# Transposes of a two-layer decoder issued as plain fp32 products with the identity

## The chip, the cores and the metric

One core of one Trainium2 chip. The metric is the device time of one execution in microseconds (us), the median of three runs; lower is better.

## The reference

Two decoder layers on x of 8 x 256 x 256 (sample, token, feature) and a context of 8 x 77 x 192, all in fp32. Every block ends in a residual sum and a layer norm. Cut to its last lines, with the cross attention as the block that holds most of the transposes:

```python
def _L0_xattn_ref(x, context, Wq, Wk, Wv, Wo, bo):      # 16 heads of 64, 77 keys
    ...
    scores = jnp.einsum('bqhd,bkhd->bhqk', q, k) * scale
    attn = jax.nn.softmax(scores, axis=-1)
    out = jnp.einsum('bhqk,bkhd->bqhd', attn, v).reshape(B, Nq, h * dh)
    return out @ Wo + bo
...
x = _layernorm(x + _L0_attn_ref(...))    # projections, convolution of 4 taps, gates
x = _layernorm(x + _L0_xattn_ref(...))   # cross attention
x = _layernorm(x + _L0_ffn_ref(...))     # shared network and 8 experts, top 2
x = _layernorm(x + _L1_attn_ref(...))    # self attention, 16 heads of 16
x = _layernorm(x + _L1_xattn_ref(...))   # cross attention
x = _layernorm(x + _L1_ffn_ref(...))     # attention over all 2048 tokens' masks, 5 register tokens
```

## The kernel before

The residual x stays in SBUF as 16 tiles of 128 tokens x 256 features. The eight samples are split over two streams of four, and each engine runs the generators of both streams in turn, one piece of each at a time, in a fixed order of instructions. A stream owns four of the eight PSUM banks and its own working tiles, so every product waits until VectorE, ScalarE or GpSimd has drained the banks that it writes. TensorE multiplies big weights as three fp32r products (`mm3`: high and low halves) and the attention's scores and weighted values as single fp32 products. The helper `tp` puts the transpose of a tile of up to 128x128 into PSUM; it serves the input of every projection (`turn_x`), the heads before and after attention (`turn_heads`, `turn_out`, `project_out`) and the softmax of the cross attention (`turn_p`). The stages follow one another: layer 0's two attentions to about 620 us, the expert network to about 1150 us, layer 1's two attentions to about 1800 us, then its last block.

Of the kernel before, what the change touches and what calls it, by code (L numbers as in the profile page):

```python
# [77 lines left out]
def part(t, pl, name, c=None):  # L78
    a, n = pl[name]
    v = t[:, a:a + n]  # L80
    return v if c is None else v.rearrange("p (c n) -> p c n", c=c)
# [37 lines left out]
def program(nc, x_in, ctx_in, w0_in, w0f_in, wu_in, wr_in, w1_in, w1f_in, const_in, out, keep):  # L119
    es = ExitStack()  # L120
    with es:
# [18 lines left out]
        ident, ones = part(cst, PC, "ident"), part(cst, PC, "ones")  # L140
# [133 lines left out]
        for st in streams:  # L274
            i, bs = st.i, st.batches
# [207 lines left out]
        @block.tensor  # L483
        def _(pe):
            def tp(o, i, n=128):
                return pe.transpose(o, i, ident[0:n, 0:n])  # L486

            def turn_x(st, b, sig):
                bk = bank(st, 0)
                for c in range(2):  # L490
                    for j in range(2):
                        t = tp(bk[:, c * 256 + j * 128:c * 256 + (j + 1) * 128], x[:, 2 * b + j, c * 128:(c + 1) * 128])
                t.then_inc(sig.up(b, "xT"), 1)
# [44 lines left out]
            def xattn(st, b, L):  # L538
# [54 lines left out]
                def turn_p(g):  # L593
                    i, a = g // 2, 4 * (g % 2)
                    for hh in range(4):
                        for j in range(2):
                            m = tp(st.ps[0:CK, 256 * hh + 128 * j:256 * hh + 128 * j + 128], v.Pf[2 * i + j][:, CK * (a + hh):CK * (a + hh + 1)])
                    m.then_inc(sig.up(b, f"t{g}"), 1)
# [129 lines left out]
            def turn_heads(st, o, v, h0, step):  # L728
                for c in range(4):
                    for j in range(2):  # L730
                        m = tp(o[:, c * 256 + j * 128:c * 256 + (j + 1) * 128], v.QK[:, j, h0 + 4 * c:h0 + 4 * c + 4, :].rearrange("p h n -> p (h n)"))
                m.then_inc(step, 1)
# [1080 lines left out]
```

## Time and profile before

| | |
|---|---|
| time, median of 3 runs | 2188.76 us (2171.11 to 2194.2) |
| the profiled execution's own time | 2193.69 us |
| its span in the trace | 2191.7 us |
| TensorE products (PE) | 1787.6 us busy, 82% of the span, 13024 records |
| TensorE weight loads (PEld) | 1439.5 us busy, 66%, 13024 records |
| VectorE, ScalarE, GpSimd | 918.1, 690.1, 432.8 us busy |
| granted TensorE clock, mean | 0.839 of full speed |

Part 2 of the page cuts the span in 40 equal slices of 55 us; a digit is the busy share of a slice, or the granted clock of TensorE, in tenths (9 is 90% or more):

```profile
PE   6686886886869999999788869858868865988978
PEld 5475775675657888888657646745755754565665
DVE  3354453443434333333534352444434535255252
...
PEclk9898987898679999999859789989989986577575
```

```text
span 2191.7 us, 29840 instructions
## 1 busy us (share of the span) xinstructions
PE 1787.6 (82%) x13024; PEld 1439.5 (66%) x13024; DVE 918.1 (42%) x1710; ACT 690.1 (31%) x830; POOL 432.8 (20%) x371
## 2 busy tenths in 40 slices
PE   6686886886869999999788869858868865988978
PEld 5475775675657888888657646745755754565665
DVE  3354453443434333333534352444434535255252
ACT  3443342423322233232233314413414321322322
POOL 1220110200123354443301231130230231000000
PEclk9898987898679999999859789989989986577575
DMA  4000000000040000000000000000000001000000
GB/s 179 1 1 1 1 1 1 1 1 1 1 173 15 15 30 29 15 15 1 1 1 1 2 28 1 1 29 1 1 29 1 1 29 58 30 28 22 1 11 10
DMA packets 8625, 42.10 MB, mean 19 GB/s; under 512 B 1072, under 2 KB 3376, under 8 KB 7472
## 3 DMA queue, kind: packets, MB, share of 16 engines
q1 hardware_dynamic: 8496, 40.21, 4.9%
q8 instruction: 102, 1.67, 0.3%
q14 instruction: 27, 0.22, 0.0%
HBM read 31.82 MB, written 8.39 MB: 18 GB/s over the span
## 4 chain that ended last, share of the span: by engine, by line
PE 67%; DVE 22%; ACT 5%; issue 3%; POOL 2%; DMA 1%; SPq 0%; POOLq 0%; DVEq 0%; ACTq 0%
PE ps L93 13%; PE ps L94 12%; PE ps L95 12%; PE ps L762 8%; DVE m L1169 7%; PE ps L486 7%; PE ps L754 4%; DVE m L1158 4%; PE ps L604 4%; DVE sm L1169 3%; PE ps L548 3%; PE ps L554 3%; DVE m L1166 3%; ACT m L897 2%; DVE r L1158 1%
## 5 line engine op out<-in xcount | busy, mean ns | idle before, releaser
L897 ACT ACTIVATE m<-ps 128x1024 f32<-128x1024 f32 (+6 forms) x296 | 220.7, 761 | 637.7 <-PE ps L95 264.1
L486 PE MATMUL ps<-cst,m 128*128 128x128 f32 (+2 forms) x1136 | 187.3, 323 | 121.7 <-POOL m L1621 52.7
L486 PEld LDWEIGHTS ps<-cst,m 128*128 128x128 f32 (+2 forms) x1136 | 155.2, 174 | 163.5 <-POOL m L1621 57.4
L1591 POOL TENSOR_SCALAR sm<-sm 128x2 f32<-128x2 f32 x40 | 10.0, 250 | 1044.3 <-DVE sm L1185 1044.3
L762 PE MATMUL ps<-m 32*128 32x256 f32 x1024 | 194.8, 552 | 3.1 <-ACT m L1066 2.8
L1158 DVE TENSOR_TENSOR m<-m,ps 128x1024 f32<-128x1024 f32 (+1 forms) x64 | 71.6, 1119 | 268.1 <-PE ps L95 191.9
L1158 DVE TENSOR_TENSOR r<-ps,r 128x512 fp32r<-128x512 f32 x120 | 82.0, 690 | 239.8 <-ACT r L897 239.6
L762 PEld LDWEIGHTS ps<-m 32*128 32x128 f32 x1024 | 129.9, 267 | 67.1 <-issue 32.4
L1066 ACT ACTIVATE m<-ps 128x1024 f32<-128x1024 f32 x128 | 130.0, 1023 | 139.1 <-PE ps L762 138.6
L1656 POOL TENSOR_TENSOR r<-m,r 128x1024 fp32r<-128x1024 f32 x48 | 115.3, 2403 | 265.9 <-ACT r L897 265.9
L93 PE MATMUL ps<-r,w0h 128*128 128x256 f32 x448 | 134.5, 300 | 37.9 <-DVE r L1158 37.6
L1169 DVE TENSOR_REDUCE m<-ps 128x8 f32<-128x2048 f32 (+1 forms) x72 | 152.1, 2167 | 25.4 <-PE ps L741 13.0
L93 PE MATMUL ps<-xTall,uw 128*128 128x512 f32 x384 | 153.6, 400 | 10.2 <-DVE xres L1158 8.7
L94 PE MATMUL ps<-xTall,uw 128*128 128x512 f32 x384 | 152.5, 397 | 0.0
L95 PE MATMUL ps<-xTall,uw 128*128 128x512 f32 x384 | 152.1, 396 | 0.0
L897 ACT ACTIVATE r<-ps 128x512 fp32r<-128x512 f32 x120 | 70.7, 597 | 235.8 <-PE ps L486 215.1
L1392 DVE COPY m<-ps 128x256 f32<-128x256 f32 x64 | 27.2, 425 | 280.3 <-PE ps L754 280.3
L94 PE MATMUL ps<-r,w0h 128*128 128x256 f32 x448 | 132.3, 295 | 0.0
L95 PE MATMUL ps<-r,w0l 128*128 128x256 f32 x448 | 132.1, 295 | 0.0
L741 PE MATMUL ps<-m 32*128 32x256 f32 x1024 | 96.5, 504 | 40.3 <-DVE m L1169 38.9
L897 ACT ACTIVATE r<-m 128x1024 fp32r<-128x1024 f32 x64 | 67.9, 1060 | 180.8 <-DVE m L1158 156.2
L93 PEld LDWEIGHTS ps<-r,w0h 128*128 128x128 f32 x448 | 91.9, 205 | 42.1 <-DVE r L1158 40.7
(172 smaller groups left out, 3928.4 us busy)
## 6 DMA issues: line engine op xcount, KB each, us to landing
raw<-wu_dram SPq DMA_DIRECT2D x12, 768.0 KB, 4.2
keep_dram<-m SPq DMA_DIRECT2D x8, 768.0 KB, 3.3
m<-keep_dram SPq DMA_DIRECT2D x8, 768.0 KB, 4.9
w1raw<-w_dram SPq DMA_DIRECT2D x1, 3840.0 KB, 14.6
w0raw<-w_dram SPq DMA_DIRECT2D x3, 1024.0 KB, 19.1
w1f<-w1f_dram SPq DMA_DIRECT2D x1, 2048.0 KB, 18.9
out_dram<-xres SPq DMA_DIRECT2D x16, 128.0 KB, 1.8
xres<-x_dram SPq DMA_DIRECT2D x1, 1536.0 KB, 12.7
```

Of the source, the lines that this page charges most:

```text
L93: pe.matmul(o, l[0], r[0], start=start, stop=False)
L94: pe.matmul(o, l[0], r[1], start=False, stop=False)
L95: return pe.matmul(o, l[1], r[0], start=False, stop=stop)
L486: return pe.transpose(o, i, ident[0:n, 0:n])
L604: m = pe.matmul(bank(st, 2 + g % 2)[r:r + 64, 256 * (hh // 2):256 * (hh // 2) + 256], v.V[:, 64 * h:64 * h + 64], v.PT[g % 2][:, 256 * hh: ...
L741: m = pe.matmul(bank(st, a)[:, 256 * j:256 * j + 256], v.qT[r:r + 32, c, 128 * j:128 * j + 128], v.kT[r:r + 32, c, :], start=True, stop=True)
L762: m = pe.matmul(bank(st, a)[:, 256 * k:256 * k + 256], v.kT[r:r + 32, u // 2, 128 * k:128 * k + 128], v.qT[r:r + 32, u // 2, :], start=Tru ...
L897: return act.activation(o, i, ACT.Copy)
L1066: act.activation(v.P[u % 3], pair(st, 0), ACT.Exp, scale=0.25).then_inc(sig.up(b, f"e{u}"), 1)
L1158: return dve.tensor_tensor(o, a, b_, op)
L1169: return dve.tensor_reduce(o, i, AX.X, op, **kw)
L1656: pool.tensor_tensor(st.r[2][:, 1024:2048], hf, st.r[2][:, 0:1024].bitcast(F32), ALU.subtract).then_inc(st.moe_pool.up(n, k, "lo"), 1)
```

## The change

The helper `tp` calls the plain product in place of the transpose. The operands, their order and the identity tile stay the same; every caller goes through it.

```diff
         @block.tensor
         def _(pe):
             def tp(o, i, n=128):
-                return pe.transpose(o, i, ident[0:n, 0:n])
+                return pe.matmul(o, i, ident[0:n, 0:n], start=True, stop=True)
```

## Rows read from the trace of the kernel before

**Rows 1.** Groups of TensorE products, shapes apart: names, shapes, count, busy, mean, idle before.

```profile
L486 PE MATMUL ps<-cst,m 128*77 128x128 f32 x512 | 98.5, 356 | 52.7 <-POOL m L1621 52.7
L486 PE MATMUL ps<-cst,m 128*128 128x128 f32 x592 | 85.9, 301 | 68.9 <-DVE m L1517 27.5 <-DVE m L1162 17.5 <-DVE m L1169 12.0
...
L588 PE MATMUL ps<-m 128*128 128x154 f32 x512 | 70.6, 295 | 0.4
...
L486 PE MATMUL ps<-cst,xres 128*128 128x128 f32 x192 | 35.8, 334 | 80.5 <-issue 36.6 <-DVE xres L1163 28.4 <-DVE xTall L1158 9.3
```

**Rows 2.** The page's chain that ended last, by line.

```profile
PE ps L93 13%; PE ps L94 12%; PE ps L95 12%; PE ps L762 8%; DVE m L1169 7%; PE ps L486 7%; PE ps L754 4%; DVE m L1158 4%; PE ps L604 4%; DVE sm L1169 3%; PE ps L548 3%; PE ps L554 3%; DVE m L1166 3%; ACT m L897 2%; DVE r L1158 1%
```

**Rows 3.** Timeline of TensorE in a cross attention: start us, us, instructions.

```profile
404.82 7.56 PE L588 MATMUL ps<-m 128*128 128x154 f32 x54
...
430.13 1.99 PE L486 MATMUL ps<-cst,m 128*77 128x128 f32 x8
...
437.93 1.10 PE L486 MATMUL ps<-cst,m 128*77 128x128 f32 x8
```

## The prediction

> TensorE bounds the kernel where the change acts: most of the chain that ended last is its work, and 7% of the span there, about 153 us, is the transposes' own line, L486 [rows 2].
>
> A transpose is one record per call: 512 of 128x77, 592 of 128x128 and 192 on the residual, 220 us busy together [rows 1]. A plain fp32 product is not: the scores at L588 are issued 4 units x 4 products x 8 samples x 2 layers = 256 times and leave 512 records, so each runs as two passes [rows 1]. Operands stay as they are, data stationary and identity moving, so the change adds one more weight load and product to every transpose and removes nothing.
>
> One pass costs about the same either way: 54 records of L588 over 154 columns took 7.56 us, 140 ns each; eight transposes over 128 columns took 1.10 us, 138 ns each, or 1.99 us, 249 ns each, earlier in the same stage [rows 3]. [...] On the chain that is the 7% share, about 130 to 150 us [rows 2]; the rest falls into waits for other engines. A part may come back: the transposes that take 249 ns run at a slow clock, and more product work between waits may raise it sooner. Brought to 138 ns, the 128x77 group would save (192 - 138) x 512, about 28 us [rows 1, 3]. Net, 125 us.
>
> It ends not slower if the second pass hides behind the first's latency and the denser stream keeps the clock up through attention, where the low clock costs more than the transposes do: about 2180 us.
>
> I predict 2315 us, 8 times in 10 between 2250 and 2375, with chances of 0.02 for faster by over 1%, 0.04 for within 1% and 0.94 for slower by over 1%.

## The result and the profile after

The changed kernel takes 2240.19 us (2233.22 to 2242.79), against 2191.48 us for the kernel before, measured again beside it: 49 us more, a ratio of 1.0249 with a 95% interval of 1.0173 to 1.0325. The time lies just under the range that was forecast. The profiled execution took 2242.79 us, with a span of 2240.8 us.

Page of the kernel after, busy time and the slices of products and clock:

```profile
PE 1891.9 (84%) x14352; PEld 1565.3 (70%) x14352; DVE 919.2 (41%) x1710; ACT 693.7 (31%) x830; POOL 433.0 (19%) x371
...
PE   6686886987788999999799688879869857998988
...
PEclk8898998998988999999869899989989987667586
```

There are 14352 - 13024 = 1328 more products and as many more weight loads, one of each for every transpose. The other engines have the same work as before. TensorE's busy time rose by only 104 us while the span rose by 49: its idle time, span less busy time, fell by 55 us, from 404 (2191.7 - 1787.6) to 349 (2240.8 - 1891.9). Its mean granted clock went from 0.839 to 0.871.

Groups of TensorE products of the kernel after, shapes apart, as in [rows 1], with the products that follow the softmax turns (L604) added:

```profile
L486 PE MATMUL ps<-cst,m 128*128 128x128 f32 x1184 | 147.4, 283 | 49.3 <-DVE m L1517 27.5 <-DVE m L1162 11.4 <-DVE m L1169 5.8
L486 PE MATMUL ps<-cst,m 128*77 128x128 f32 x1024 | 141.4, 299 | 42.4 <-POOL m L1621 42.4
...
L588 PE MATMUL ps<-m 128*128 128x154 f32 x512 | 70.6, 295 | 0.4
L604 PE MATMUL ps<-m 77*64 77x256 f32 x512 | 65.8, 389 | 0.0
L486 PE MATMUL ps<-cst,xres 128*128 128x128 f32 x384 | 64.9, 331 | 73.5 <-issue 33.8 <-DVE xres L1163 27.4 <-DVE xTall L1158 6.8
...
L486 PE MATMUL ps<-cst,m 8*128 8x8 f32 x64 | 7.8, 252 | 0.0
```

The same L604 group in the kernel before, and the smallest group of transposes there:

```profile
L604 PE MATMUL ps<-m 77*64 77x256 f32 x512 | 81.8, 461 | 0.0
...
L486 PE MATMUL ps<-cst,m 8*128 8x8 f32 x32 | 3.2, 207 | 0.1
```

Each L486 group has twice the records, and the three big ones are busy for less than twice as long: the 128x77 ones, the softmax turns, went from 98.5 to 141.4 us. All transposes together went from 223 to 362 us, 138 more. TensorE's other products, which the diff does not touch, took 34 us less (1564 before, 1530 after), L604 16 us of it: its mean fell from 461 to 389 ns, and in the stretch below the granted clock was 1.00 in place of 0.50. The span adds up from these: 138 - 34 - 55 of idle time is 49 us.

Timeline of TensorE in the same cross attention as [rows 3], kernel after:

```profile
426.34 3.83 PE L486 MATMUL ps<-cst,m 128*77 128x128 f32 x32 [1.53 <-POOL m L1621]
430.10 1.08 PE L604 MATMUL ps<-m 77*64 77x256 f32 x8
431.12 1.97 PE L486 MATMUL ps<-cst,m 128*77 128x128 f32 x16
433.02 1.08 PE L604 MATMUL ps<-m 77*64 77x256 f32 x8
```

The kernel before:

```profile
424.40 1.98 PE L604 MATMUL ps<-m 77*64 77x256 f32 x8
426.30 1.99 PE L486 MATMUL ps<-cst,m 128*77 128x128 f32 x8
428.22 1.98 PE L604 MATMUL ps<-m 77*64 77x256 f32 x8
430.13 1.99 PE L486 MATMUL ps<-cst,m 128*77 128x128 f32 x8
```

Eight turns of two passes take 1.97 us after, at a granted clock of 1.00 (431.1 to 433.1 us); eight turns of one pass took 1.99 us before, at 0.50 (430.1 to 432.2 us). The second pass is free here, and the L604 products between the turns take 1.08 us in place of 1.98.

The chain that ended last by line, more digits than the page, kernel before and then kernel after:

```profile
by line: PE ps L93 12.8%; PE ps L94 12.1%; PE ps L95 12.1%; PE ps L762 8.0%; DVE m L1169 6.7%; PE ps L486 6.6%; PE ps L754 4.3%; DVE m L1158 4.1%; PE ps L604 3.6%; issue 3.3%; DVE sm L1169 3.0%; PE ps L548 2.6%; PE ps L554 2.6%; DVE m L1166
```

```profile
by line: PE ps L93 12.3%; PE ps L486 11.9%; PE ps L94 11.7%; PE ps L95 11.6%; PE ps L762 7.7%; DVE m L1169 6.2%; PE ps L754 4.3%; DVE m L1158 4.2%; issue 3.0%; DVE sm L1169 2.9%; PE ps L604 2.8%; PE ps L554 2.5%; PE ps L548 2.5%; DVE m L116
```

L486 has 6.6% of 2191.7 us, 145 us, before and 11.9% of 2240.8 us, 267 us, after: 122 us more. The span grew by 49, so the rest of the chain became 73 us shorter, L604 from 79 to 63 us and L93 to L95 from 811 to 798 us among it. Not all of that is TensorE's. Added up piece by piece, its other lines are 31 us of the 73, and pieces of VectorE and ScalarE about 40 us, which are no longer on the chain. The same by engine, before and then after:

```profile
PE 67%; DVE 22%; ACT 5%; issue 3%; POOL 2%; DMA 1%; SPq 0%; POOLq 0%; DVEq 0%; ACTq 0%
```

```profile
PE 69%; DVE 21%; ACT 4%; issue 3%; POOL 2%; DMA 1%; SPq 0%; POOLq 0%; DVEq 0%; ACTq 0%
```

By stage (columns: length, busy time and records of PE, PEld, DVE, ACT, POOL, then granted clock, DMA share, GB/s): layer 0, the expert network, layer 1's two attentions, the last block. Kernel before:

```profile
110.00:615.00 505.00, 389.75 (x2656) 336.60 (x2654) 223.20 (x432) 180.96 (x226) 60.31 (x72) 0.84 0.00 1
615.00:1056.00 441.00, 420.89 (x2375) 369.81 (x2376) 162.22 (x328) 131.76 (x134) 173.36 (x68) 0.96 0.10 36
1056.00:1790.00 734.00, 589.80 (x4275) 452.31 (x4274) 325.04 (x540) 236.31 (x307) 150.06 (x173) 0.86 0.02 7
1790.00:2191.00 401.00, 319.53 (x3282) 221.04 (x3280) 168.35 (x337) 101.23 (x119) 25.36 (x39) 0.66 0.07 26
```

Kernel after, the last two cut where the same work ends (the last turn of the residual starts at 1790.7 before and 1823.6 after):

```profile
110.00:615.00 505.00, 400.03 (x2958) 358.04 (x2956) 223.70 (x433) 181.76 (x227) 60.44 (x72) 0.90 0.01 4
615.00:1056.00 441.00, 425.30 (x2399) 375.35 (x2400) 162.04 (x327) 130.87 (x133) 173.37 (x68) 0.97 0.09 33
1056.00:1823.00 767.00, 648.45 (x4916) 519.26 (x4915) 325.27 (x540) 237.44 (x307) 150.14 (x173) 0.89 0.02 7
1823.00:2240.00 417.00, 348.00 (x3618) 249.86 (x3616) 168.77 (x337) 103.10 (x119) 25.39 (x39) 0.71 0.07 25
```

The expert network's up-products start at 631.1 before and 629.7 after and end at 1056.1 in both: layer 0 paid for its second passes in full. In these two traces the whole difference lies behind it, 33 us in layer 1's attentions and 16 us in the last block. From 110 to 615 us the transposes were busy 60.1 us before and 89.6 after, all of TensorE 389.8 and 400.0: so the transposes took 30 us more, TensorE's other products 19 us less, and TensorE idled 10 us less.

### The profile page after: what moved, and what is told of

Read it like the earlier page. It is cut to its first block, busy times and chain, and to the rows that moved or that the text cites. A ratio compares the mean times of both kernels' runs of the same rounds, so it can differ in the third digit from the quotient of the medians.

```text
span 2240.8 us, 32496 instructions
## 1 busy us (share of the span) xinstructions
PE 1891.9 (84%) x14352; PEld 1565.3 (70%) x14352; DVE 919.2 (41%) x1710; ACT 693.7 (31%) x830; POOL 433.0 (19%) x371
## 4 chain that ended last, share of the span: by engine, by line
PE 69%; DVE 21%; ACT 4%; issue 3%; POOL 2%; DMA 1%; SPq 0%; POOLq 0%; DVEq 0%; ACTq 0%
PE ps L93 12%; PE ps L486 12%; PE ps L94 12%; PE ps L95 12%; PE ps L762 8%; DVE m L1169 6%; PE ps L754 4%; DVE m L1158 4%; DVE sm L1169 3%; PE ps L604 3%; PE ps L554 3%; PE ps L548 3%; DVE m L1166 2%; DVE r L1158 1%; ACT m L897 1%
## 5 line engine op out<-in xcount | busy, mean ns | idle before, releaser
L486 PE MATMUL ps<-cst,m 128*128 128x128 f32 (+2 forms) x2272 | 296.3, 289 | 91.7 <-POOL m L1621 42.4
L486 PEld LDWEIGHTS ps<-cst,m 128*128 128x128 f32 (+2 forms) x2272 | 273.7, 181 | 123.5 <-POOL m L1621 46.9
L93 PE MATMUL ps<-xTall,uw 128*128 128x512 f32 x384 | 153.4, 400 | 9.5 <-DVE xres L1158 8.0
L93 PE MATMUL ps<-r,w0h 128*128 128x256 f32 x448 | 132.8, 296 | 33.1 <-DVE r L1158 33.1
L95 PE MATMUL ps<-xTall,uw 128*128 128x512 f32 x384 | 152.2, 396 | 0.0
L95 PE MATMUL ps<-r,w0l 128*128 128x256 f32 x448 | 130.2, 291 | 0.0
L486 PE MATMUL ps<-cst,xres 128*128 128x128 f32 x384 | 64.9, 331 | 73.5 <-issue 33.8
```

The lines of the kernel that those rows point to most:

```text
L93: pe.matmul(o, l[0], r[0], start=start, stop=False)
L95: return pe.matmul(o, l[1], r[0], start=False, stop=stop)
L486: return pe.matmul(o, i, ident[0:n, 0:n], start=True, stop=True)
```

## The experiments

The first theory (A) had two parts: a second pass costs nearly a whole pass of TensorE, and plain products in the place of transposes bring the clock up, which pays part of it back. Rival B: only how much TensorE has to do matters for the clock, not the kind. Rival C: the second pass hides in TensorE's waits, and the clock plays no part.

**Every transpose issued twice.**

```diff
 def tp(o, i, n=128):
+    pe.transpose(o, i, ident[0:n, 0:n])
     return pe.transpose(o, i, ident[0:n, 0:n])
```

> Every transpose stays a transpose and is issued twice into the same place, so TensorE gets as many passes as with the change (2656 of them) but no plain product among them. Theory A (the second pass costs nearly a full pass, and plain products in the place of transposes bring the clock up, which pays most of it back): the granted clock stays near the 0.839 of before, and the time is well above the changed kernel's 2240 us, 2270 to 2350 us. Rival B (any denser stream of passes brings the clock up, the kind does not matter): clock near 0.87, time 2225 to 2255 us. Rival C (the second pass hides in waits of TensorE, the clock plays no part): clock near 0.84 and a time of 2225 to 2255 us all the same.

2232.34 us (2228.34 to 2235.70), against 2190.51 before: ratio 1.0209 (1.0154 to 1.0265), and a clock of 0.870:

```profile
core 0: 2233.7 us, clock 0.870
```

The part of A on the kind of pass falls. Issued twice, transposes bring the clock to 0.870, products to 0.871, and the time is within 8 us of the changed kernel's. Rival B holds. C said that the clock plays no part, and the clock rose; but its waits are there, as TensorE idled 55 us less than before in this run too (2233.7 us of span, 1884.9 busy).

**One bf16 product for each transpose.** It multiplies only the upper 16 bits of every word.

```diff
 def tp(o, i, n=128):
-    return pe.transpose(o, i, ident[0:n, 0:n])
+    return pe.matmul(o, i.bitcast(BF16)[:, 1::2], ident[0:n, 0:n].bitcast(BF16)[:, 1::2], start=True, stop=True)
```

> Each transpose becomes one plain product in bf16 of the upper halves of the fp32 words (the lower halves are left out): product kind, but one pass, and with half the bytes per column. Theory A: the clock rises to 0.86 or more without a second pass to pay, so the time falls below before by 30 to 80 us, 2110 to 2160 us. Rival B: the stream is no denser than before, so the clock stays near 0.84 and the time within 20 us of before, 2170 to 2210 us. Rival C: 2180 to 2195 us, clock without effect.

2278.15 us (2276.57 to 2280.17), ratio 1.0425 (1.0378 to 1.0473): 88 us slower than before, which none of the three had expected. Clock, then the groups of its products:

```profile
core 0: 2277.3 us, clock 0.781
```

```profile
L604 PE MATMUL ps<-m 77*64 77x256 f32 x512 | 122.1, 644 | 0.0
...
L486 PE MATMUL ps<-cst,m 128*77 128x128 bf16 x512 | 68.8, 312 | 63.5 <-POOL m L1621 57.2 <-ACT m L897 6.3
L486 PE MATMUL ps<-cst,m 128*128 128x128 bf16 x592 | 52.4, 243 | 80.0 <-DVE m L1517 27.5 <-DVE m L1162 19.9 <-DVE m L1158 17.1
...
L486 PE MATMUL ps<-cst,xres 128*128 128x128 bf16 x192 | 20.8, 251 | 83.0 <-issue 37.6 <-DVE xres L1163 29.6 <-DVE xTall L1158 10.3
```

The turns became cheaper, 144 us busy in place of 223, and TensorE's other products dearer by 124 us: L604 took 122.1 us in place of 81.8, all TensorE 1832.6 in place of 1787.6. TensorE also idled 41 us longer. The clock fell from 0.839 to 0.781, and that cost more than the turns saved. That it fell because TensorE had less to do per turn is rival B carried further than it had been stated; as the kind of pass and the data type changed too, this run alone does not show it.

**Only the softmax turns as products, and all but them.** The 512 calls in `turn_p`, or the 816 others.

```diff
-  m = tp(st.ps[0:CK, 256 * hh + ...       # in turn_p
+  m = tp_plain(st.ps[0:CK, 256 * hh + ... # first kernel; in the second tp is plain and turn_p transposes
```

> Only the 512 transposes of the cross attention's softmax become plain products; the other 816 stay transposes. Theory A with the place of the repayment: these stand between products at the half clock, so their second passes are paid by the faster clock there; time within 20 us of before (2170 to 2210 us), the following products (77x64) fall from a mean of 461 ns to about 390 ns. A rival by which every extra pass costs the same share of the 49 us: 512 of 1328, so 19 us more than before.

> The complement: the 816 other transposes become plain products, the 512 of the cross attention's softmax stay transposes. Theory A with its place: the whole loss lies here, 40 to 75 us above before, 2230 to 2265 us, with the products after the softmax turns still at about 460 ns. The rival of equal shares: 816 of 1328, 30 us above before, near 2220 us.

The softmax turns alone: 2212.70 us (2211.23 to 2213.19), ratio 1.0124 (1.0079 to 1.0170), 22 us more, clock 0.853. All but them: 2226.11 us (2221.85 to 2231.00), ratio 1.0188 (1.0138 to 1.0237), 36 us more, clock 0.846. The loss is not in one place: 22 and 36 us are 43 and 44 ns for each turn, as the rival of equal shares had it. The intervals are wide, 17 to 37 and 30 to 52 us, and the two parts add up to 58 us, not 49. A second pass does not pay for itself at the softmax turns over the whole kernel, though it does in the stretch shown above. In the first kernel L604 took 389 ns, as expected:

```profile
L489 PE MATMUL ps<-cst,m 128*77 128x128 f32 x1024 | 153.7, 315 | 38.8 <-POOL m L1624 38.8
...
L607 PE MATMUL ps<-m 77*64 77x256 f32 x512 | 65.8, 389 | 0.0
```

(The lines are shifted by three: L489 are the softmax turns, L607 is L604 of before.) In the second kernel it took 422 ns, less than the 461 of before, not the same.

Busy time of TensorE in the two kernels:

```profile
PE 1824.2 (83%) x13536; PEld 1492.7 (68%) x13536; DVE 918.7 (42%) x1710; ACT 690.5 (31%) x830; POOL 433.1 (20%) x371
```

```profile
PE 1874.2 (84%) x13840; PEld 1530.1 (69%) x13840; DVE 918.9 (41%) x1710; ACT 693.9 (31%) x830; POOL 433.1 (19%) x371
```

With their spans, 2211.1 and 2227.7 us, and the busy time of their transposes, the difference to the kernel before is made up like this, in us of the profiled executions:

| turned into products | span | transposes | other products | TensorE idle |
|---|---|---|---|---|
| all 1328 | +49 | +138 | -34 | -55 |
| the 512 softmax turns | +19 | +58 | -21 | -17 |
| the 816 others | +36 | +93 | -7 | -51 |

The softmax turns were paid back by the clock and by waits alike. The second passes of the others went into waits of TensorE for the most part, with a clock of only 0.846: that is the half of rival C which holds.

What was left is whether the clock really sets the end, and what a second pass costs when the clock has nothing to pay back.

**Filling a wait.** The kernel before, with TensorE turning the identity into a free bank 16 times in each of its 16 waits ahead of the softmax turns. The two waits change places, so that the fillers run between them.

```diff
 if g == 0:
-    pe.wait_ge(*st.x_pool[L].at(b, "p1"))
     pe.wait_ge(*dve_.at(b, "u2"))
+    for _ in range(16):
+        tp(bank(st, 0)[:, 0:128], ident)
+    pe.wait_ge(*st.x_pool[L].at(b, "p1"))
```

> The kernel before, all transposes as they were, with 16 throwaway transposes of the identity in each of the 16 waits of TensorE ahead of the softmax turns (about 3.3 us each, 52.7 us in all); nothing is left out. Theory A, revised after the four runs (what counts for the clock is how much TensorE has to do, not the kind of pass; the clock then pays for passes): more work in an idle stretch, none of it on the path, so the clock stays full through the softmax turns, the mean over the span rises to 0.86 or more and the time falls below before, 2140 to 2180 us; the 77x64 products fall from 461 ns to about 390. Rival C (the clock has no part in the end time, second passes simply hide in waits): 2185 to 2215 us, the same or later where the fillers run past the wait.

2152.23 us (2150.20 to 2158.33), against 2193.13 before: ratio 0.982 (0.9791 to 0.9849), 41 us faster with 256 more passes. Clock, and the softmax turns, L604 and the fillers:

```profile
core 0: 2148.2 us, clock 0.865
```

```profile
L486 PE MATMUL ps<-cst,m 128*77 128x128 f32 x512 | 70.5, 282 | 7.3 <-ACT m L899 3.8 <-POOL m L1623 3.5
L604 PE MATMUL ps<-m 77*64 77x256 f32 x512 | 65.8, 389 | 0.0
...
L486 PE MATMUL ps<-cst 128*128 128x128 f32 x256 | 35.5, 298 | 21.3 <-DVE m L1160 21.3
```

The turns fell from 98.5 to 70.5 us and L604 from 81.8 to 65.8; TensorE was busy 1775.7 us, 12 less than before. Windows of the turns and values, 421 to 432 us, the kernel before and then the filled one:

```profile
421.00:432.00 11.00, 11.00 (x48) 7.60 (x46) 4.64 (x10) 5.67 (x7) 4.73 (x4) 0.50 0.01 1
```

```profile
421.00:432.00 11.00, 11.00 (x92) 7.67 (x91) 4.82 (x7) 8.07 (x11) 0.00 (x0) 1.00 0.00 0
```

TensorE is busy throughout in both, at 0.50 of its clock in one and 1.00 in the other: 48 records against 92, the last 1.4 us of the filled one already with the projection that follows. Work put in a wait, ahead of the stretch, made that difference, and the clock does have a part in the end time: there rival C falls. One of the sixteens of fillers:

```profile
412.51 1.97 PE L486 MATMUL ps<-cst 128*128 128x128 f32 x16 [1.54 <-DVE m L1160]
```

**Filling the wait, and the softmax turns as products.** The same fillers, with `tp_plain` in `turn_p`.

> The same fillers, and the 512 softmax turns as plain products. The clock is then full with or without the second passes, so they have nothing to pay themselves back with. Theory A: 35 to 60 us above the kernel with fillers alone (512 passes of about 119 ns are 61 us), against the 22 us that the same 512 cost without fillers. Rival C (a second pass costs about 43 ns because it hides): again about 22 us above the kernel with fillers alone.

2198.17 us (2193.75 to 2201.27), ratio to before 1.0016 (0.9993 to 1.0039), so 46 us above the kernel with fillers alone, run on the same chip. Its clock is about the same:

```profile
core 0: 2195.3 us, clock 0.869
```

The 512 second passes cost 46 us, 90 ns each, where the clock was already up (0.865), and 22 us, 43 ns each, where they also raised it, from 0.839 to 0.853. But the fillers took away waits too, in which a second pass can hide. Page of this kernel and of the one with fillers alone:

```profile
PE 1829.7 (83%) x13792; PEld 1494.0 (68%) x13792; DVE 918.7 (42%) x1710; ACT 690.5 (31%) x830; POOL 433.0 (20%) x371
```

```profile
PE 1775.7 (83%) x13280; PEld 1442.3 (67%) x13280; DVE 918.1 (43%) x1710; ACT 689.4 (32%) x830; POOL 433.0 (20%) x371
```

The softmax turns' own busy time grew by 55 us both ways, from 70.5 to 125.3 with fillers and from 98.5 to 153.7 without. With fillers the rest of TensorE's work took 1 us less and its idle time fell by 7; without them these were 19 and 17 us. So of the 28 us between the two pairs of profiled executions about 18 came through the clock and about 10 through waits.

## Why the prediction was right in kind and too high

The kernel became 49 us slower because each of its 1328 transposes runs as two passes of TensorE in place of one, which kept TensorE busy with transposes for 138 us more. It lost only 49 us because two things took back 89: TensorE idled 55 us less, as second passes ran where it had waited for other engines, and its other products, which the change does not touch, took 34 us less, at a mean granted clock of 0.871 in place of 0.839.

Two pairs of runs show both. With throwaway transposes in waits of TensorE ahead of the softmax turns (the 512 transposes of 128x77 in the cross attentions) the clock was 0.865 and the time 2152 us in place of 2193, with every transpose as it was. The second passes of the 512 softmax turns then cost 46 us, and without the throwaway work 22. In the profiled executions, where these are 47 and 19 us, about 18 us of the difference lay in the rest of TensorE's work, which was shortened only where the clock had not been raised before, and about 10 us in waits that the throwaway work had filled.

- A plain fp32 product leaves two records, so every transpose gains one: right. The products went from 13024 to 14352, by exactly 1328: the 1296 that were counted and 32 small ones of 8x8. At a granted clock of 1.00 a record of 128 columns took about 120 ns (32 in 3.83 us, from 426.34 us).
- A pass costs the same whether it is a transpose or a product: right. Sixteen passes of products took 1.97 us at a granted clock of 1.00, as did sixteen throwaway transposes in a wait (412.5 to 414.5 us, also 1.00), and a kernel that issued every transpose twice took 2232 us, close to the 2240 of the change.
- Of the second passes 130 to 150 us lie on the chain that sets the end, and the rest falls into waits for other engines: right in kind. The 130 to 150 us were an estimate from the 7% that the first passes have of the chain, 153 us [rows 2]. TensorE idled 55 us less, and the transposes' part of the chain grew by 122 us, from 145 to 267. The 125 us that were forecast as the net are 153 less 28; 130 to 150 less 28 would have been 102 to 122.
- Second passes were priced like the first, which were busy for 223 us: too high, as busy time grew by 138. At a granted clock of 1.00 eight transposes in a row took 1.10 us [rows 3] and sixteen passes 1.97, which is 0.23 us less than twice 1.10, or about 15 us over the 64 groups of softmax turns, an estimate. The softmax turns' first passes took 192 ns each; where the clock had been raised, their 512 second passes added 55 us, 107 ns each. How much of the transposes' shorter time is the clock's and how much comes from passes close behind one another stays open.
- The clock gives back 28 us: this step failed. It counted only the first passes of the softmax turns. These do gain 28 us at a raised clock (98.5 us before, at a mean of 0.839, and 70.5 at 0.865, with throwaway work ahead of them), but second passes ran at a raised clock too (the 32 in 3.83 us, at 1.00), and all other products were put at nothing: they took 34 us less, 16 us of it the products behind the softmax turns. On the chain the transposes' part grew by 122 us, near the 125 of the forecast, and the rest of the chain, which the forecast left as it was, became 73 us shorter: that makes the 49 that were measured.
- The way to no loss that was named, a clock kept up through attention, is part of what happened. In layer 0, together with the waits, it paid for all: there the transposes took 30 us more, other products 19 us less, TensorE idled 10 us less, and the expert network's up-products ended at 1056.1 us in both traces. In layer 1 it did not, where the clock rose from 0.86 to 0.89 in the attentions and from 0.66 to 0.71 in the last block. That the low clock costs more in attention than the transposes do is not shown. And little of a second pass hid behind the first at a clock of 1.00: eight more passes made 1.97 us of 1.10.

The first reading of the two traces, that plain products raise the clock where transposes do not, was wrong. The kernel that issues each transpose twice had a clock of 0.870, the changed one 0.871, and throwaway transposes alone brought the clock to 1.00 in a stretch that had 0.50 before (421 to 432 us).

Not tried: what the second passes of the 816 other transposes cost with the clock held up. With those alone as products the kernel took 2226 us, 36 more than before: its clock was only 0.846, its other products took 7 us less, and TensorE idled 51 us less. So there the waits, and not the clock, took back most.

## What to carry to other kernels

Before pricing work added to or taken from TensorE, read two things in the stretches around it: the granted clock, and how long TensorE waits there. Here the clock was 0.50 at the softmax turns (421 to 432 us) and TensorE waited 52.7 us ahead of them, and added passes came back in part: a softmax turn's second pass cost 43 ns, and 90 where throwaway passes had raised the clock and filled waits. Price the clock over everything that TensorE does there, not over the changed instructions alone. A wait of TensorE ahead of that stretch was a place for throwaway passes: 256 of them made this kernel 41 us faster.

## What the hardware showed that was not expected

Cheaper turns made the kernel slower: with one bf16 product for each transpose the turns were busy 144 us in place of 223, the mean granted clock fell from 0.839 to 0.781, TensorE's other products took 124 us more, and the time rose by 88 us to 2278 us. And 256 passes whose result nobody reads, put where TensorE waited 52.7 us in all, took its busy time from 1787.6 to 1775.7 us and the time from 2193 to 2152 us.
